# A 128-row stationary operand where edges are placed, six gathers in a row in the sum layers, and slabs of 3128 columns

### What does this kernel compute?

```python
h = maximum(layernorm(x), 0)
for W_l, W_r, b in two_layers:                       # max layers
    aggr = segment_max(h[src], dst, num_segments=3125)
    out = where(isfinite(aggr), aggr, 0) @ W_l + b + h @ W_r
    h = relu(out / maximum(norm(out), 1e-12))
x = x + h
h = maximum(layernorm(x), 0)
for w, sl, b in two_layers:                          # sum layers
    xt = einsum("nd,rde->rne", h, w)                 # 8 relations
    h = relu(segment_sum(xt[edge_type, src], dst, num_segments=3125) + h @ sl + b)
out = x + h
```

### What was edited?

Three edits. In placing the edges the stationary operand of each matmul takes 128 one-hot rows in place of 68: it runs on over the rows that are also the moving operand, and three further rows are made in the first two sets so that all 128 are filled; the product has 128 partitions, of which the copies read 68 as before. In the sum layers a window's six gathers are issued in a row and then all 24 summing matmuls of the window before; they had been issued three gathers, 15 summing matmuls, three gathers, 9 summing matmuls. In the max layers the slabs have 3128 columns in place of 3200, so each matmul has 391 in place of 400 and each maximum 1564 in place of 1600; GpSimd clears the last 72 columns of `acc` once.

```diff
@@ -1302,9 +1302,12 @@
 GRP, GW = 5, 25
 GC = JJ * GW
 HI_ROWS = 2 * NT + 3 * LPH
+HOT_ROWS = HI_ROWS + 2 * LPL
 LCAP = 176
 NPAD = NT * P
-HALF_N = NPAD // 2
+BANK_N = 391
+HALF_N = 4 * BANK_N
+NC = 2 * HALF_N
 SLABS = 2 * NT
 PK_ROWS, PK_W = 1629, 64
 WSPLIT = ((0, 7), (7, 6), (13, 6), (19, 6))
@@ -1317,7 +1320,6 @@
 QUADS = [(q, 4 * q, min(4, NT - 4 * q)) for q in range(7)]
 CHUNKS = FT * CAP // P
 RRING, MRING, GRING, LSLOTS = 12, 2, 6, 4
-BATCH = CHUNKS // 2
 WGROUP = 16
 TILES = -(-NW // TILE_WINDOWS)
 EDGE_FILLS, PRE_CONSTS, ALL_CONSTS = 4, 11, 25
@@ -1472,9 +1474,9 @@
 
 
         with ExitStack() as scope:
-            hots = [sb(scope, "hots0", [P, HI_ROWS + 2 * LPL, GC], BF16)]
+            hots = [sb(scope, "hots0", [P, HOT_ROWS, GC], BF16)]
             ft = {f: sb(scope, f"t_{f}", [P, GRP, JJ, GW], BF16) for f in FIELDS}
-            hots.append(sb(scope, "hots1", [P, HI_ROWS + 2 * LPL, GC], BF16))
+            hots.append(sb(scope, "hots1", [P, HOT_ROWS, GC], BF16))
             max_st = sb(scope, "max_st", [P, NW * (NB + LPL)], BF16)
             sum_st = sb(scope, "sum_st", [P, NW * 2 * LPL], BF16)
             lists = sb(scope, "lists", [P, 3, LIST], BF16)
@@ -1496,9 +1498,9 @@
         with ExitStack() as both:
             x2 = sb(both, "x2", [P, NT, D])
             with ExitStack() as scope:
-                v_ring = sb(scope, "v_ring", [P, VRING, NPAD], BF16)
-                hot_ring = sb(scope, "hot_ring", [P, HRING, NPAD], BF16)
-                dist = sb(scope, "dist", [P, NPAD], BF16)
+                v_ring = sb(scope, "v_ring", [P, VRING, NC], BF16)
+                hot_ring = sb(scope, "hot_ring", [P, HRING, NC], BF16)
+                dist = sb(scope, "dist", [P, NC], BF16)
                 acc = sb(scope, "acc", [P, NPAD])
                 ring = sb(scope, "ring", [P, LRING, LROWS, D])
                 ends = sb(scope, "ends", [P, NB, D])
@@ -1650,7 +1652,7 @@
                     store_rows(l, g)
 
             sp.wait_ge(prep_done, 1)
-            sp.wait_ge(pads_clear, 2)
+            sp.wait_ge(pads_clear, 3)
             sp.dma_start(x2[:, 0:FT, :], x_tiles[:, :, :]).then_inc(x2_in, 16)
             sp.dma_start(x2[0:rest_n, FT, :], x[FT * P:NODES, :]).then_inc(x2_in, 16)
             max_layer(0)
@@ -1754,7 +1756,8 @@
             pool.memset(keys_w[:, :], 0.0).then_inc(lists_clear, 1)
             pool.wait_ge(prep_done, 1)
             pool.memset(x2[:, FT, :], 0.0).then_inc(pads_clear, 1)
-            pool.memset(v_ring[:, :, NODES:NPAD], 0.0).then_inc(pads_clear, 1)
+            pool.memset(v_ring[:, :, NODES:NC], 0.0).then_inc(pads_clear, 1)
+            pool.memset(acc[:, NC:NPAD], 0.0).then_inc(pads_clear, 1)
             pool.wait_ge(zero_out, 16 * 6)
 
             def leftovers(l):
@@ -1859,7 +1862,7 @@
                         act.wait_ge(slab_full, 2 * (kk - HRING) + 2)
                     act.activation(hot_ring[:, kk % HRING, :], dist[:, :], ACT.Relu, bias=one_c[:, :], scale=-1.0).then_inc(hot_a, 1)
 
-            act.wait_ge(pads_clear, 2)
+            act.wait_ge(pads_clear, 3)
             max_layer(0)
             root(2, False)
             split(2, h_m[:, :, :], rest_m[:, :, :])
@@ -1867,7 +1870,7 @@
             root(3, False)
             root(4, True)
             split(3, h_m[:, :, :], rest_m[:, :, :])
-            act.wait_ge(pads_clear, 3)
+            act.wait_ge(pads_clear, 4)
 
             def sum_layer(m):
                 dst_t = hT2 if m == 0 else hT
@@ -1885,7 +1888,7 @@
                         if n >= RRING:
                             act.wait_ge(r_used, n - RRING + 1)
                         act.copy(R[:, n % RRING, :], ps[:, n % GRING, 0:3 * D]).then_inc(r_ready, 1)
-                        if w >= WGROUP and w % WGROUP == 1 and q == 3:
+                        if w > WGROUP and w % WGROUP == 1 and q == CHUNKS - 1:
                             close(w // WGROUP - 1)
                 close(WGROUPS - 1)
 
@@ -1938,8 +1941,8 @@
                     for v in range(n):
                         for j in range(JJ):
                             c = j * GW + v0 + v
-                            mm = pe.matmul(ps[0:HI_ROWS, 4 * (sg % 2) + i, v * width:(v + 1) * width],
-                                           buf[:, 0:HI_ROWS, c], buf[:, HI_ROWS:HI_ROWS + width, c],
+                            mm = pe.matmul(ps[:, 4 * (sg % 2) + i, v * width:(v + 1) * width],
+                                           buf[:, 0:P, c], buf[:, HI_ROWS:HI_ROWS + width, c],
                                            start=(j == 0), stop=(j == JJ - 1))
                     mm.then_inc(scat_full, 1)
 
@@ -1967,9 +1970,9 @@
                             pe.wait_ge(acc_done, 2 * (kk - 1) + half + 1)
                         for part in range(3):
                             for n in range(4):
-                                c = HALF_N * half + n * 400
-                                mm = pe.matmul(ps[:, 4 * half + n, 0:400], h_parts[:, i, part, :],
-                                               hot_ring[:, kk % HRING, c:c + 400], start=(part == 0), stop=(part == 2))
+                                c = HALF_N * half + n * BANK_N
+                                mm = pe.matmul(ps[:, 4 * half + n, 0:BANK_N], h_parts[:, i, part, :],
+                                               hot_ring[:, kk % HRING, c:c + BANK_N], start=(part == 0), stop=(part == 2))
                         mm.then_inc(slab_full, 1)
                 pe.wait_ge(end_in, 16 * NB * (l + 1))
                 pe.wait_ge(acc_done, 2 * SLABS * (l + 1))
@@ -2045,23 +2048,19 @@
                                   start=(r == 0), stop=False)
                     pe.matmul(ps[:, 7, 0:n1 - n0], w_s[m][:, :], src_t[:, n0:n1], start=False, stop=True).then_inc(w_full, 1)
 
-                def scatter_second(w):
-                    for q in range(BATCH, CHUNKS):
+                def scatters(w):
+                    for q in range(CHUNKS):
                         scatter(w, q)
                     scatter_rest(w)
 
                 for w in range(NW):
-                    if w >= WGROUP and w % WGROUP == 1:
+                    for q in range(CHUNKS):
+                        gather(w, q)
+                    if w > WGROUP and w % WGROUP == 1:
                         close(w // WGROUP - 1)
-                    for q in range(BATCH):
-                        gather(w, q)
                     if w:
-                        scatter_second(w - 1)
-                    for q in range(BATCH, CHUNKS):
-                        gather(w, q)
-                    for q in range(BATCH):
-                        scatter(w, q)
-                scatter_second(NW - 1)
+                        scatters(w - 1)
+                scatters(NW - 1)
                 close(WGROUPS - 1)
                 pe.wait_ge(w_out, WGROUPS * (m + 1))
                 for q, i0, t in QUADS:
@@ -2233,7 +2232,7 @@
                 if kind == 0:
                     equal(lo_at, "b", 1, NB)
                     equal(0, "cell", 1, 2 * NT)
-                    step(equal(lo_at + NB, lo, 0, LPL))
+                    step(equal(lo_at + NB, lo, 0, P - HI_ROWS - NB if sg < 2 else LPL))
                     step(dve.tensor_tensor(buf[:, lo_at:lo_at + NB, :], buf[:, lo_at:lo_at + NB, :], field("lane", g, NB), ALU.mult))
                 else:
                     equal(0, "tile", 0, FT)
@@ -2288,7 +2287,7 @@
             step(dve.tensor_copy(key_t[:, :, :].rearrange("p q w -> p (q w)"), ps[:, 2, :].bitcast(BF16)[:, 0:CHUNKS * P]))
             dve.sem_inc(prep_done, 1)
             dve.wait_ge(weights_in, 160)
-            dve.wait_ge(pads_clear, 2)
+            dve.wait_ge(pads_clear, 3)
 
             def max_layer(l):
                 def make_hot(kk):
@@ -2322,8 +2321,8 @@
                         make_hot(kk + 2)
                     for half in range(2):
                         dve.wait_ge(slab_full, 2 * kk + half + 1)
-                        part = acc[:, half * HALF_N:(half + 1) * HALF_N].rearrange("p (n c) -> p n c", c=400)
-                        full = ps[:, 4 * half:4 * half + 4, 0:400]
+                        part = acc[:, half * HALF_N:(half + 1) * HALF_N].rearrange("p (n c) -> p n c", c=BANK_N)
+                        full = ps[:, 4 * half:4 * half + 4, 0:BANK_N]
                         if k:
                             dve.wait_ge(acc_done, 2 * kk + half - 1)
                             dve.tensor_tensor(part, part, full, ALU.max).then_inc(acc_done, 1)
```

### Where does the old version spend its time?

How to read it: one execution, slowest core, us unless ns; L and a number is a source line. 1 busy time by engine, 2 the same in 40 slices (tenths; PEclk the granted TensorE clock), 3 DMA queues, 4 the chain that set the end, 5 groups by cost and what they waited for, 6 DMA issues and landing times.

```text
span 2255.9 us, 43982 instructions
## 1 busy us (share of the span) xinstructions
PE 1732.5 (77%) x17157; PEld 1195.5 (53%) x17157; DVE 1463.5 (65%) x4213; ACT 1091.1 (48%) x1767; POOL 923.7 (41%) x955
## 2 busy tenths in 40 slices
PE   0002699993888836888831899999998799999998
PEld 0001699992444423444421566666665566666666
DVE  2996877833999927999927555555554455555554
ACT  0003000004877706877601566666666566666665
POOL 4000000005777244777340555555552555555553
PEclk9997555556999967999966899999999899999999
DMA  1002000005777415777510533333321532333322
GB/s 46 0 0 71 1 1 12 1 4 193 263 258 255 170 48 194 247 263 252 174 45 22 191 109 95 108 108 94 108 84 31 190 110 93 110 101 101 108 86 61
DMA packets 99952, 248.76 MB, mean 110 GB/s; under 512 B 29610, under 2 KB 60168, under 8 KB 96986
## 3 DMA queue, kind: packets, MB, share of 16 engines
q1 hardware_dynamic: 62280, 169.38, 20.9%
q0 software_dynamic: 37456, 76.49, 12.6%
HBM read 212.08 MB, written 33.72 MB: 109 GB/s over the span
## 4 chain that ended last, share of the span: by engine, by line
PE 45%; issue 21%; DVE 19%; POOL 10%; DMA 3%; ACT 1%; SPq 1%; DVEq 0%; ACTq 0%; POOLq 0%
PE ps L2021 20%; PE ps L2007 13%; DVE acc L2329 8%; POOL ring L1770 7%; PE ps L2031 6%; PE ps L2044 4%; POOL ends L1777 2%; DVE ring L2312 1%; DVE run_f L2094 1%; PE ps L1971 1%; DMA rows<-ring 1%; DVE hot_ring L2298 1%; DVE add_f L2092 1%; POOL raw L1745 1%; DVE pick_f L2097 1%
## 5 line engine op out<-in xcount | busy, mean ns | idle before, releaser
L1887 ACT CAST R<-ps 128x384 bf16<-128x384 f32 x1500 | 621.6, 488 | 363.5 <-PE ps L2007 363.5
L1971 PE MATMUL ps<-hot_ring,h_parts 128*128 128x400 bf16 x2400 | 441.8, 335 | 94.2 <-DVE acc L2329 56.9
L2021 PE MATMUL ps<-M,R 128*128 128x200 bf16 x4500 | 474.0, 251 | 1.4 <-issue 1.4
L2021 PEld LDWEIGHTS ps<-M,R 128*128 128x128 bf16 x4500 | 358.4, 98 | 161.1 <-issue 155.2
L1770 POOL DMA_INDIRECT ring<-table,list_idx x352 | 346.4, 984 | 147.4 <-issue 106.9
L1787 POOL DMA_INDIRECT RL<-table,lidx_t x250 | 236.7, 947 | 415.4 <-PE ps L2031 359.9
L1971 PEld LDWEIGHTS ps<-hot_ring,h_parts 128*128 128x128 bf16 x2400 | 221.9, 98 | 314.2 <-issue 126.1
L2406 DVE COPY S<-ps 128x200 f32<-128x200 f32 x250 | 91.8, 367 | 445.2 <-PE ps L2031 445.2
L2007 PE MATMUL ps<-h_parts,hot 128*32 128x384 bf16 x6000 | 337.9, 332 | 44.4 <-issue 22.4
L2329 DVE TENSOR_TENSOR acc<-acc,ps 128x1600 f32<-128x1600 f32 x196 | 354.9, 1813 | 5.2 <-PE ps L1971 5.1
L1790 POOL DMA_INDIRECT RL<-table,lidx_t x250 | 266.6, 1066 | 77.3 <-issue 77.3
(11 more groups left out here) (255 smaller groups left out, 1167.4 us busy)
## 6 DMA issues: line engine op xcount, KB each, us to landing
v_ring<-V_d SPq DMA_DIRECT2D x100, 781.2 KB, 6.4
v<-lane_d SPq DMA_DIRECT2D x62, 768.0 KB, 4.2
rows<-ring SPq DMA_DIRECT2D x22, 1000.0 KB
RL<-table,lidx_t POOLq DMA_INDIRECT x500
ring<-table,list_idx POOLq DMA_INDIRECT x352
table<-h_parts SPq DMA_DIRECT2D x2, 2304.0 KB
table<-sum_st SPq DMA_DIRECT2D x1, 1536.0 KB
table<-h_m SPq DMA_DIRECT2D x1, 1536.0 KB
```

The source lines that it names most:

```text
L1887: act.copy(R[:, n % RRING, :], ps[:, n % GRING, 0:3 * D]).then_inc(r_ready, 1)
L1971: mm = pe.matmul(ps[:, 4 * half + n, 0:400], h_parts[:, i, part, :], hot_ring[:, kk % HRING, c:c + 400], start=(part == 0), stop=(part == 2))
L2021: mm = pe.matmul(ps[:, 6, 0:NKEYS], R[:, n % RRING, part * D:(part + 1) * D], M[:, ww % MRING, q, :], start=(q == 0 and part == 0), stop=F ...
```

### How long did it take before?

| | before |
|---|---|
| median of 3 runs | 2261.27 us (2260.91 to 2262.22) |
| the profiled execution | 2257.62 us, its span 2255.9 us |
| busy over the span | PE 1732.5, weight loads 1195.5, DVE 1463.5, ACT 1091.1, POOL 923.7 us |
| stretch 280 to 340 us (placing edges) | 60.00 us: PE busy 60.00, DVE 46.24, granted clock 0.50 |
| stretch 560 to 820 us (first max layer) | 260.00 us: PE busy 204.14, DVE 232.98, ACT 179.17, clock 0.96 |
| stretch 1250 to 1700 us (sum layers) | 450.00 us: PE busy 448.42, DVE 240.57, ACT 292.38, clock 0.99 |
| weight loads, L1941: 128x68 bf16, columns 200 elements apart | x2000, mean 225 ns |
| weight loads, L2021: 128x128 bf16, columns side by side | x4500, mean 98 ns |
| copies PSUM to ring, L1887 | x1500, busy 621.6 us, mean 488 ns |

### What did the forecast say?

It took strided stationary loads to bound placing edges, TensorE the sum layers and VectorE's maximum the max layers. In stages following each other, -46, -56 and -8 sum to -110 us, giving 2151 us, range 2128 to 2185.

### Did it help?

The kernel now needs 3.4% less time.

The changed kernel takes 2182.88 us (median of 4 runs, 2181.48 to 2184.25) against 2261.09 us for the kernel before (4 runs in the same session): ratio 0.9655, 95% interval 0.9641 to 0.9669, or 78 us less. The forecast was 2151 us with a range of 2128 to 2185, so the time lies inside it, but only 2 us from its slow end: 110 us had been counted and 78 came.

The account below looks back on a forecast made before the run.

Parts of the forecast that it names:

- -46: Placing edges: VectorE's 40 us of waiting go and TensorE's last set ends about 7 us sooner, -46 us.
- -56: Sum layers: two of four changes between gathers and summing matmuls, about 0.12 us each, go in 250 windows; -56 us taken.
- -8: Max layers: 36 elements fewer take 38 ns from each of 200 maxima, and one-hot rows shrink too, -8 us.
- quick path: Placing edges: strided 128-column loads may load fast, as the sum layers' 128 adjacent columns do in 98 ns.
- the pitch falls to some 95 ns, VectorE sets the pace: Placing edges: with quick loads, matmuls start every 95 ns or so instead of 129, and VectorE becomes the limit.
- The forecast's way to the other side: Placing edges: 128 strided columns load slowly, 129 to 242 ns, adding 226 us, ending about 2375 us; chance of slower 0.05.
- VectorE's maximum bounds both layers: Max layers: VectorE's maximum, 1813 ns each, sets the pace, so shortening it shortens the layers, -8 us.

### Why was the prediction right in the direction and 32 us too far?

**The main cause.** Of the 78 us, the row of six gathers gives 51 (alone it took 2209.8 us against 2260.7) and the 128-row stationary operand 26 (alone 2234.5); the slabs of 3128 columns give 1.6 (alone 2259.05, interval 0.7 to 4.7 us). The three singles add up to 79 us by their medians (82 by the ratios, of which the two large ones are known to about 3 us each), so nothing speaks against independent stages, as the forecast had it. The measured 2183 us lies inside the range of 2128 to 2185 by 2 us: the three terms of the sum, -46, -56 and -8, were all too large, and the range held only just.

**The sum layers: right, and nearly in size.** The forecast was that each change between gathers, which run on 32-column tiles of the array, and full-width matmuls costs about 0.12 us, that two of four a window vanish, and that ScalarE and VectorE keep up: -56 us. The window fell from 3.48 to 3.26 us and the sum layers by 52.5 us. A change costs about 0.1 us and not 0.12: the forecast took all time above streaming for the change, but within a row, too, the summing matmuls start every 86 ns (18 of them in 1.56 us) and not every 83. That the change of kinds is what was saved, and not a wait for ScalarE's copies, shows in what stayed the same: from the last six summing matmuls to the next gathers it is 0.61 us in both kernels. TensorE was busy all of the time before and is now, at full clock; the trace calls the change of kinds busy, and only the distances of starts show it. By the Trainium skill, "TensorEngine Tiling (Array Packing)", section on key properties, changing the tiling mode drains the engine; the trace agrees in that each change costs 0.09 to 0.11 us, and whether it is a drain it does not show.

**Placing edges: the right mechanism, too large a term (-25 for -46).** The forecast said that the load of 68 strided columns sets the pace and that 128 might take a quick path. That held: extra matmuls in the same place with so few columns to stream that only the load counts started every 127 ns with 68 strided stationary columns and every 62 ns with 128. The step that failed is "the pitch falls to some 95 ns, VectorE sets the pace", the pitch being the time from one matmul's start to the next. It fell to 108.5 ns with 57 moving columns and 120.7 with 64, so TensorE still set the pace and VectorE kept 18.1 of its 40.5 us of waiting. The stage took 233.1 us from first to last matmul in place of 258.2. What took over was the moving operand, whose columns also lie 400 bytes apart: the extra matmuls started every 108 ns with 57 strided moving columns and every 61 ns with 57 adjacent ones, at the same clock and the same stationary operand. Seven columns more cost 12.2 ns, which is 1.74 ns a column; with both operands adjacent, 57 columns took 46 ns in all, 0.81 ns a column, in a stretch at a clock of 0.58. With the stationary columns side by side instead and the moving ones strided it stayed at 104 ns. Before the change this cost was hidden: 57 and 64 columns had the same spacing, because the slower load covered both. From that equality the forecast rightly took the load for the limit, but it gave the new pitch no term for streaming, of which the equality only showed that it was below 129 ns. Nothing in the trace before gave the 95 ns either. The Trainium skill, "TensorE: Matmul & The Clock Gate", section on weight-path perf modes, lets strided weights take the fast path; the 62 against 127 ns bear it out. The forecast's way to the other side, that 128 strided columns load at the slow pace, did not come; its price was also added up wrongly. With 226 us more there and the other two gains of 64 us the sum is 2423 us and not 2375. The Trainium skill, "SBUF — State Buffer", in the section on the DMA port swizzle, states 16-byte lines and a penalty for each access that crosses to a new one; the 108 against 61 ns with moving columns 400 bytes apart agree with it.

**The max layers: right in the instruction, wrong at the end (-1.6 us alone, for -8).** Each maximum did get 36 ns shorter (for 36 columns fewer; the forecast's 0.96 elements a ns does not follow from 1600 in 1.8 us, which are 0.89 a ns and would give 41 ns), but in the two profiled executions the layers and what lies between and behind them came out 2.3 us longer. The step that failed is that VectorE's maximum bounds both layers. It bounds the first. What follows a layer waits for the last scan of the leftover edges, and in the second layer the scans follow GpSimd's fetches. In the first layer the fetches start 17 us ahead of the slabs, the scans never wait, and 5 us were gained. In the second they start when the table is stored, 6 us ahead of the slabs, and that layer went from 254.4 to 258.7 us. The chain of waits of the kernel before had said so for that layer, 877.2 to 1131.6 us:

```profile
by line: POOL ring L1770 60.0%; issue 21.0%; DVE acc L2329 10.6%; DMA rows<-ring 3.7%; DVE ring L2312 2.1%; DMA ring<-table,list_idx 1.8%; DVE hot_ring L2298 1.2%; PE ps L1971 0.9%; POOLq L1767 0.0%; DVEq L2328 0.0%
```

and for the first, 543.4 to 795.4 us, which alone had been read:

```profile
by line: DVE acc L2329 58.9%; issue 15.2%; DVE ring L2312 11.3%; PE ps L1971 6.7%; DVE hot_ring L2298 5.5%; DMA rows<-ring 3.7%; DVEq L2328 0.1%
```

A group of 16 fetches took 226.9 / 175 x 16 = 20.7 us; the scans take up a new group every 4.1 slabs, which was 4.1 x 5.04 = 20.7 us at the first layer's pace. At that pace the layer stood in balance. With slabs of 4.94 us, as in the first layer after, the scans want a group every 20.3 us, while the fetches themselves slowed to 230.7 / 175 x 16 = 21.1 us a group; over the ten groups behind the first that is an estimated 8 us, and the scans did wait 8.6 us for rows. Those waits stand in VectorE's order between the maxima and hold up the slabs. With slabs of 3128 columns and only the start of the scans moved two slabs back in that layer (the other two edits left out) the waits were gone and the slab matmuls took 246 us in place of 258, but the last scan started only 3.3 us sooner, since the scans had been let in later. That shows that the tie to the fetches had held the slabs at 258 us. Two things are to be told apart. That the layer did not gain its 5 us comes from its being bound by the fetches: in five kernels with 3200 or 3128 columns the slabs took 27.4 to 28.1 us longer than the fetches from first to last. That it lost 4 us goes with the fetches, which went from 226.9 to 230.7 us. The stretch between the two layers (81.8 us before) and that between the second and the first gather of the sum layers (118.6) each took 1.5 us more; this does not belong to the slabs, since the kernel with the six gathers alone shows it too (83.6 and 119.9 us), and was not looked into.

### What carries over to other kernels?

If an operand's size does not move the spacing of the matmuls, it only says that another cost covers it; when that cost is to go, bound the next one from its own data (here a strided moving operand at about twice the time of an adjacent one) before giving the gain to another engine. A TensorE that is busy all the time can still lose time between kinds of matmul: set the distance of starts across a change against that within a row, and put like work in rows. Read the chain of waits for every copy of a repeated stage, since two layers of one code can be bound by different engines. A shorter instruction gains nothing where another engine bounds the stage.

### What did the runs show that was not expected?

- The moving operand pays for its stride: at a granted clock of 0.50 and with the same stationary operand, 57 columns 400 bytes apart set a spacing of 108 ns, and 57 adjacent ones 61 ns, which is already the floor of the load.
- GpSimd's fetches got longer though nothing in them changed. In the second layer 15 of the 176 take over 1.1 us, before as after, and each of them overlaps VectorE's making of a one-hot slab. On the timelines of POOL and DVE, first before, then after:

```profile
1005.98 0.95 POOL L1770 DMA_INDIRECT ring<-table,list_idx  x1 [0.30 <-issue]
1007.23 0.94 POOL L1770 DMA_INDIRECT ring<-table,list_idx  x1 [0.30 <-issue]
1008.48 1.32 POOL L1770 DMA_INDIRECT ring<-table,list_idx  x1 [0.30 <-issue]
...
1007.86 1.13 DVE L2298 TENSOR_SCALAR hot_ring<-v_ring,lane 128x3200 bf16<-128x3200 bf16 x1
```

```profile
984.30 0.94 POOL L1773 DMA_INDIRECT ring<-table,list_idx  x1 [0.30 <-issue]
985.54 1.70 POOL L1773 DMA_INDIRECT ring<-table,list_idx  x1 [0.30 <-issue]
987.55 0.94 POOL L1773 DMA_INDIRECT ring<-table,list_idx  x1 [0.30 <-issue]
...
985.40 1.03 DVE L2297 TENSOR_SCALAR hot_ring<-v_ring,lane 128x3128 bf16<-128x3128 bf16 x1
```

The fetch of 1.32 us overlaps VectorE's one-hot slab of 1007.86 to 1008.99 us, that of 1.70 us the one of 985.40 to 986.43; both end 0.81 us after the slab does. All 30 are alike: each ends either 0.12 us behind the one-hot slab that it overlaps, or 0.81 to 0.82 us behind it, and never between. An ordinary fetch that had already run for 0.6 us when the slab began was not slowed (0.94 us); the longest of the layer had run for over 2 us by then, and what held it up is open. So where in a fetch the slab falls sets the loss. Before, most of the slowed fetches took 1.14 to 1.33 us; after, most take 1.39 to 1.43 or 1.58, and the layer's longest fetch went from 3.4 to 4.0 us. What the 15 took beyond 0.94 us adds up to 7.8 us before and 11.0 after, which is 3.1 of the 3.7 us by which the 176 fetches went from 226.9 to 230.7 us. So the fetches became slower while the slabs became faster. By the Trainium skill, "SBUF — State Buffer", section on terms, the two engines share a pair of ports that one of them holds for a whole instruction; the fixed distances to the end of the slab agree. That the other overlap comes from the changed rhythm of slabs against fetches was only argued, not tested: the kernels with 3200 columns lose 7.8 to 8.2 us in this layer and those with 3128 10.5 to 11.6, but no run moved the slabs against the fetches alone.
